# A four-stage layer pair on one core: 36 score groups instead of 40 in the second attention, and loads issued in the stage in front

## The chip, the cores and the metric

One core of a Trainium2 chip runs the whole program. TensorE (PE) multiplies, VectorE (DVE), ScalarE (ACT) and GpSimd (POOL) work on what it leaves in PSUM and on SBUF, and SyncE (SP) issues the transfers, which 16 DMA engines carry. The metric is the time of one execution on the device in microseconds, the median of several; lower is better. The profile is of one execution more, and its times are from the start of that execution's span.

## The reference

Two layers over x of 4 x 2048 tokens and 256 features. What is computed, cut to what matters:

```python
xn = layernorm(x)
r, i = sigmoid(xn@Wa + ba), sigmoid(xn@Wx + bx)                       # recurrence over the tokens
at = sigmoid(Lam) * exp(-r*log(8));  y = scan(at, sqrt(1-at*at)*i*xn)
top_vals, top_idx = top_k(softmax(mean_t(xn@Wr + br)), 4)             # 4 of 16 heads for each batch
Q, K, V = (heads(xn@W + b)[top_idx] * g for W, b in (q, k, v))        # 64 wide
x = x + y + softmax(Q @ K.T / 8) @ V  @ Wo + bo                       # full attention, 4 x 4 heads
xn = layernorm(x)
Q, K, V = (heads(xn@W + b) for W, b in (q, k, v))                     # 16 heads of 16
a = softmax(where(causal, Q @ K.T / 4, -1e10)) @ V @ W_o + b_o        # causal attention, 4 x 16 heads
prev = shift_by_one(xn);  xr, xk = mu_r*xn + (1-mu_r)*prev, mu_k*xn + (1-mu_k)*prev
out = x + a + sigmoid(xr@W_r.T) * (relu(xk@W_k.T)**2 @ W_v.T)
```

Several biases and weights are drawn much larger than the rest, so products that need it are made of two parts, a rounded one (hi) and the rest (lo).

## The kernel before

The program is a chain of functions, each a block of five instruction streams (one for each engine) with semaphores between them: recurrence and route (the first layer's scan, and the choice of four heads for each batch), project0, attend0, between, attend1, close. A stage begins when the one before it has ended on all engines. B = 4 batches, blocks of 512 tokens (BLOCK), QB = 4 of them in a batch, so 16 blocks of tokens (NBLK); tiles of P = 128; S = 4 tiles in a block; C = 2 halves of the 256 features. `pipelined` writes a body out for the first and last steps and as a loop of `unroll` steps between; `at(d)` is the step d ahead. `straight` writes all of them out.

**project0** projects the block of tokens on the four chosen heads of the batch. On SyncE, 24 transfers bring the weights and biases of the four heads of a batch (6 a head; `weights`), and for each block it stores qk_hi and qk_lo (two transfers of 512 KB each) and v. ScalarE rounds the weights to w_hi at the first block of a batch (L579), VectorE makes w_lo (L602). There is one buffer of w_hi and w_lo, so both wait for the last product of the batch before. ScalarE then makes hi from the product and VectorE lo (L590, L619).

**attend0** works in 8 units of two heads; a unit has four query blocks. `load` on SyncE brings q_hi, k_hi, q_lo, k_lo (1 MB each) and v (1 MB) four blocks ahead, the first ones at the head of the stage. For each query block, a coarse product of q_hi and k_hi (L787) gives the maxima that VectorE reads (L911); transposed and sent back by a little transfer they are a row of minus the maximum. Then for 16 key tiles the full score is the sum of four products (L777), ScalarE takes the exponential (L862), PE multiplies with v (L800), and GpSimd adds up 12 of 16 tiles of exponentials (L888), 22 additions a block; VectorE adds the other four.

**between** multiplies with Wo, adds and normalises, projects for the second layer, and does the feed-forward part, 16 blocks. Its 14 weight transfers and the first blocks of x, o0 and y0 are issued at its head, and TensorE, GpSimd and VectorE wait for all of the weights. It also loads the first unit of attend1 into `first_qs`, `first_ks`, `first_v`.

**attend1** has 16 units of four heads. A unit is a list of 40 groups (q, kt): the score of key tile kt against query block q, for kt up to the diagonal. A group is four score tiles, one a head, up to 512 columns wide; of the four key tiles on the diagonal of a block, three are narrower (384, 256 and 128 columns). A score tile (L1567) goes to one of three PSUM banks, ScalarE takes the exponential (L1617) into a ring of 16 tiles, GpSimd zeroes the upper triangle of a 128x128 square of each diagonal tile (L1652), and four products with the values (L1580) sum to `pv_ps`. The row with minus the maximum of each query is not known from the scores themselves: it comes from 80 *pairs* in a unit. A pair is the product of a query tile with up to 512 keys for two heads (L1539), a mask product on the diagonal (L1545), and a reduction by VectorE (L1670, a tile of 128x2xwidth). Two pairs stand in each group; they run LEAD = 44 pairs, 22 groups, ahead of the groups that use them. After the last pair of a query block the maxima are reduced again, transposed by a *ride* in some pair's bank ("peak"), cast to `row`, and sent by four transfers of 2 KB into the 49th row of qs (L1512, issued by SyncE after that ride has been read). The first score of a query block waits for them (`row_in`). "Turn" rides transpose a finished block of output, which VectorE scales and SyncE stores (L1517).

The order on each engine is written out by the loop over groups, on PE:

```python
for g in range(NG):
    work = {n % 2: (s, t, n, rides) for s, t, n, rides in pairs_at(at, g)}
    score(before_, g_, G1 - 1); score(cur, g, 0)
    for half in range(2):
        if half in work: pair(*work[half])
    for h in range(1, G1 - 1): score(cur, g, h)
    pv(before_, g_)
```

On SyncE a unit begins with `load` of the next (L1394, L1395: 12 transfers of 256 KB and the values, 1 MB), as soon as the last values product of the unit before is done; then come the rides of each group in order. The load is waited for by the first pair of the next unit.

**close** multiplies o1 with W_o and adds base, block by block, each loaded three blocks ahead.

## Time and profile before

| | us |
|---|---|
| median of 3 runs (lowest, highest) | 4072.14 (4066.33, 4074.34) |
| the profiled execution | 4065.21 |
| its span | 4063.5, mean granted clock 0.921 |
| PE busy | 3718.5 (92%) |
| DVE busy | 2932.3 (72%) |
| ACT busy | 2279.0 (56%) |
| POOL busy | 1501.6 (37%) |
| DMA moved | 314.66 MB, 77 GB/s |

A row of a timeline has the start, the duration, the engine, the line and operation with what it writes and reads, and in square brackets how long the engine was idle before it and what ended that. SPq is SyncE's queue. A row of windows has the stretch and its length, then busy time and (in brackets) instructions of PE, PE's weight load, DVE, ACT and POOL, the granted clock, the busy share of the DMA engines and GB/s. A row of groups of instructions has busy us and mean ns of one, then the idle time before them; a row of waits the us in total, the times and the longest.

### The profile page before, as it was taken

To read this page: it belongs to the slowest core of one execution; us is meant where nothing else is said; L and a number is where in the kernel's file an instruction comes from. 1 tells how busy PE (TensorE), PEld (TensorE's weight loads), DVE (VectorE), ACT (ScalarE), POOL (GpSimd) and SP (SyncE) were. 2 spreads that over 40 slices of the span, in tenths; PEclk is the share of its full clock that TensorE was granted. 3 is DMA by queue.
4 is the path that set the end of the run, shared out by engine and by line. 5 is a ranking of instruction groups with operands and counts; after the bars stand their busy time and mean duration, and the time that the engine had idled before them with its cause. 6 is when DMAs were issued, how large, how long until landed. Compare 5 with 4: busy or idle time off the path is not lost. (4 is left out here: it accounts for less than half of the span.)

```text
span 4063.5 us, 78472 instructions
## 1 busy us (share of the span) xinstructions
PE 3718.5 (92%) x24368; PEld 2039.4 (50%) x24368; DVE 2932.3 (72%) x4028; ACT 2279.0 (56%) x4283; POOL 1501.6 (37%) x1862
## 2 busy tenths in 40 slices
PE   6758599999999999979996999999999999999997
PEld 3457255555555555457774444444444444444436
DVE  7745688888878788447775888887778787878832
ACT  7833154554545455534441677776667676767761
POOL 1100277777777777844441111111111111111110
PEclk9979699999999999979996899999999998989978
DMA  4348201101101010046665233333333333222107
GB/s 130 119 158 294 108 6 61 61 7 61 58 10 58 9 61 7 9 156 213 209 208 116 38 48 48 47 48 49 48 49 47 49 49 46 39 39 44 31 6 252
DMA packets 261024, 314.66 MB, mean 77 GB/s; under 512 B 65914, under 2 KB 209402, under 8 KB 248314
## 3 DMA queue, kind: packets, MB, share of 16 engines
q1 hardware_dynamic: 260602, 309.43, 29.5%
q8 instruction: 216, 3.54, 0.4%
q14 instruction: 206, 1.69, 0.2%
HBM read 166.11 MB, written 134.22 MB: 74 GB/s over the span
## 5 line engine op out<-in xcount | busy, mean ns | idle before, releaser
L1670 DVE TENSOR_REDUCE attend_part<-attend_item_ps 128x2 f32<-128x1024 f32 (+3 forms) x1280 | 1302.0, 1060 | 327.2 <-PE attend_item_ps L1539 231.2
L1617 ACT ACTIVATE attend_probs<-attend_score_ps 128x512 f32<-128x512 f32 (+3 forms) x2560 | 1195.0, 536 | 567.0 <-PE attend_score_ps L1567 550.8
L888 POOL TENSOR_TENSOR attend_sum_p<-attend_sum_p,attend_probs 128x512 f32<-128x512 f32 x640 | 886.5, 1413 | 234.2 <-ACT attend_probs L862 227.7
L862 ACT ACTIVATE attend_probs<-attend_score_ps,attend_scale_u 128x512 f32<-128x512 f32 x1024 | 625.2, 684 | 583.8 <-PE attend_score_ps L777 577.6
L1652 POOL TENSOR_SCALAR_AFFINE_SELECT attend_probs<-attend_probs 128x128 f32<-128x128 f32 x1024 | 290.2, 292 | 1479.4 <-ACT attend_probs L1617 1462.1
L911 DVE TENSOR_REDUCE attend_part<-attend_item_ps 128x1 f32<-128x512 f32 x1024 | 657.1, 685 | 123.8 <-PE attend_item_ps L787 119.0
L800 PE MATMUL attend_pv_ps<-attend_probs,attend_v 128*64 128x512 f32 x2048 | 469.0, 600 | 0.0
L1567 PE MATMUL attend_score_ps<-attend_qs,attend_ks 49*128 49x512 f32 (+3 forms) x1280 | 392.5, 479 | 15.2 <-ACT attend_probs L1617 13.9
L1567 PE MATMUL attend_score_ps<-first_qs,first_ks 49*128 49x512 f32 (+3 forms) x1280 | 382.7, 472 | 23.7 <-issue 16.4
L1567 PEld LDWEIGHTS attend_score_ps<-attend_qs,attend_ks 49*128 49x128 f32 x1280 | 185.3, 201 | 326.0 <-ACT attend_probs L1617 281.5
L1567 PEld LDWEIGHTS attend_score_ps<-first_qs,first_ks 49*128 49x128 f32 x1280 | 181.4, 199 | 317.5 <-ACT attend_probs L1617 279.2
L1580 PE MATMUL attend_pv_ps<-attend_probs,attend_v 128*32 128x512 f32 (+3 forms) x2560 | 330.9, 592 | 7.3 <-ACT attend_probs L1617 1.5
L1580 PE MATMUL attend_pv_ps<-attend_probs,first_v 128*32 128x512 f32 (+3 forms) x2560 | 324.3, 581 | 6.6 <-ACT attend_probs L1617 1.6
L787 PE MATMUL attend_item_ps<-attend_k_hi,attend_q_hi 64*128 64x512 f32 x1024 | 264.5, 481 | 55.7 <-DVE attend_part L911 28.6
L1539 PE MATMUL attend_item_ps<-first_ks,first_qs 48*128 48x512 f32 (+3 forms) x1280 | 265.4, 443 | 30.2 <-DVE attend_part L1670 21.5
L800 PEld LDWEIGHTS attend_pv_ps<-attend_probs,attend_v 128*64 128x64 f32 x2048 | 136.0, 137 | 252.9 <-issue 201.8
L1539 PE MATMUL attend_item_ps<-attend_ks,attend_qs 48*128 48x512 f32 (+3 forms) x1280 | 250.0, 416 | 11.4 <-DVE attend_part L1670 7.5
L777 PE MATMUL attend_score_ps<-attend_q_hi,attend_k_hi 64*128 64x512 f32 x1024 | 239.3, 446 | 6.5 <-ACT attend_probs L862 3.3
L777 PE MATMUL attend_score_ps<-attend_minus,attend_unit_row 64*128 64x512 f32 x1024 | 214.9, 401 | 0.0
L777 PE MATMUL attend_score_ps<-attend_q_hi,attend_k_lo 64*128 64x512 f32 x1024 | 213.9, 400 | 0.9 <-issue 0.9
L777 PE MATMUL attend_score_ps<-attend_q_lo,attend_k_hi 64*128 64x512 f32 x1024 | 213.1, 399 | 0.0
L787 PEld LDWEIGHTS attend_item_ps<-attend_k_hi,attend_q_hi 64*128 64x128 f32 x1024 | 120.9, 195 | 164.8 <-DVE attend_part L911 125.2
(213 smaller groups left out, 4808.7 us busy)
## 6 DMA issues: line engine op xcount, KB each, us to landing
qk_hi<-project_hi SPq DMA_DIRECT2D x32, 512.0 KB, 4.4
qk_lo<-project_lo SPq DMA_DIRECT2D x32, 512.0 KB, 5.6
attend_v<-v SPq DMA_DIRECT2D x16, 1024.0 KB, 19.2
parts<-between_hi SPq DMA_DIRECT2D x32, 512.0 KB, 3.6
parts<-between_lo SPq DMA_DIRECT2D x32, 512.0 KB, 4.0
v<-between_vs SPq DMA_DIRECT2D x64, 256.0 KB, 3.0
first_qs<-parts SPq DMA_DIRECT2D x48, 256.0 KB, 8.6
first_ks<-parts SPq DMA_DIRECT2D x48, 256.0 KB, 18.7
```

The source lines that it names most:

```text
L777: mm = e.matmul(score_ps[:, y % BANKS], lhs, rhs, start=(n == 0), stop=(n == 3))
L787: e.matmul(item_ps[:, slot], q_hi[rows, s.side, s.q * BLOCK + j * P:s.q * BLOCK + (j + 1) * P], k_hi[rows, s.side, kc * BLOCK:(kc + 1) * B ...
L800: mm = e.matmul(pv_ps[w * DH0:(w + 1) * DH0, :], v[:, s.side, x, w * DH0:(w + 1) * DH0], probs[:, x % RING, w], start=(x == 0), stop=(x == ...
L862: e.activation(probs[:, x % RING, w], score_ps[:, (x * W + w) % BANKS], ACT.Exp, scale=scale_u[:, s.side, w:w + 1]).then_inc(exp_done, 1)
L888: e.tensor_tensor(sum_p[:, s.slot, w], a, probs[:, x % RING, w], ALU.add).then_inc(added_p, 1)
L911: e.tensor_reduce(part[:, w, x // QB, x % QB:x % QB + 1], item_ps[:, slot], AX.X, ALU.max).then_inc(item_read, 1)
L1539: mm = e.matmul(bank[:, w, 0:width], qs[s.slot][rows, u_, tile:tile + P], ks[s.slot][rows, u_, kc * BLOCK:kc * BLOCK + width], start=True, ...
L1567: e.matmul(score_ps[:, x % BANKS, off:], ks[s.slot][rows, h // W, kt * P:(kt + 1) * P], qs[s.slot][rows, h // W, q * BLOCK + off:(q + 1) * ...
L1580: mm = e.matmul(pv_ps[h * HV:(h + 1) * HV, off:], v[s.slot][:, kt, h * HV:(h + 1) * HV], probs[:, (g * G1 + h) % RING, off:], start=(kt == ...
L1617: e.activation(probs[:, x % RING, off:], score_ps[:, x % BANKS, off:], ACT.Exp, scale=DH1 ** -0.5).then_inc(exp_done, 1)
L1652: e.affine_select(out=tile, in_=tile, compare_op=ALU.is_ge, fill=0.0, base=0, pattern=[[1, P]], channel_multiplier=-1).then_inc(masked, 1)
L1670: last = e.tensor_reduce(part[:, u_ * W:(u_ + 1) * W, j, kc], bank[:, :, 0:width], AX.X, ALU.max)
```

## The change

- *attend1, groups*: the list has 36 groups. The 384-column tile (kt = 4q+1) and the 128-column tile (kt = 4q+3) of a query block are one group and share each bank: one exponential of 512 columns for both, two pieces of score and of values product. The 256-column tile stays a group.
- *attend1, pairs*: 72 instead of 80. The diagonal tiles j = 2 (384 columns) and j = 0 (128) share an item bank (two reductions in one pair); the rides for "peak" and "turn" have new places, always in a pair of 256 columns: the peak of block 2 in group 0, that of block 3 in group 21, of block 0 in group 0 of the next unit, of block 1 in group 3. LEAD stays 44.
- *attend1, order*: pieces of neighbouring score tiles are interleaved (`scores`); only the values product waits for the values (`v_in`).
- *close* gets W_o and base (16 blocks of 512 KB) from `load_last`, one block in group 24 of each unit of attend1.
- *between* gets its weights and the first two blocks of x, o0 and y0 from `load_middle`, issued by SyncE in the third block from the end of attend0.
- *attend0* gets its first unit (now 3 MB) from project0, after block 8 of 16. The store is qk0 and v0 in full precision, and ScalarE rounds (8 copies of 512 columns a unit, in the block three ahead) and GpSimd subtracts in place (8 a unit, in the blocks one and two ahead).
- *project0* stores q and k unsplit: ScalarE makes the even, VectorE the odd two of four; three transfers a block instead of five. w_hi and w_lo have two buffers and are made at the end of the last block of a batch. Half of the first weights are issued by ScalarE. All blocks are written out.

```diff
 # attend1
-    GROUPS = [(q, kt) for q in range(QB) for kt in range(S * (q + 1))]
+    for q in range(QB):
+        GROUPS += [(q, [Piece(kt, 0, 0, BLOCK)]) for kt in range(S * q + 1)]
+        GROUPS += [(q, [Piece(S * q + 1, P, P, 3 * P), Piece(S * q + 3, 3 * P, 0, P)]), (q, [Piece(S * q + 2, 2 * P, 2 * P, 2 * P)])]
-    PAIRS = [(q, j, u, kc) for q in range(QB) for j in range(S) for u in range(U) for kc in range(q + 1)]
+    RIDES_OF = {0: (0, 3), 1: (3, 5), 2: (3, 5), 3: (3, 8)}
+    for q in range(QB):
+        rest = [(u, [Tile(j, kc, 0, BLOCK)]) for j in range(S) for u in range(U) for kc in range(q)]
+        rest += [(u, [Tile(S - 1, q, 0, BLOCK)]) for u in range(U)]
+        rest += [(u, [Tile(2, q, 0, 3 * P), Tile(0, q, 3 * P, P)]) for u in range(U)]
+        for u, place in enumerate(RIDES_OF[q]):
+            rest.insert(place, (u, [Tile(1, q, 0, 2 * P)]))
+        PAIRS += [(q, u, tiles) for u, tiles in rest]
...
+    PEAK_RIDE = [ride(q + 1, 0) for q in range(QB - 1)] + [NP + ride(0, 1)]
+    TURN_RIDE = [NP + ride(0, 0), NP + ride(1, 1), NP + ride(2, 1), NP + ride(3, 1)]
...
                 for g in range(NG):
+                    if g == LOAD_LAST_AT and at(0) is not None:
+                        load_last(e, at(0).t)
...
+            def scores(heads):
+                left = [list(GROUPS[g][1]) for _, g, _ in heads]
+                while any(left):
+                    for i, (s, g, h) in enumerate(heads):
+                        if not left[i] or (len(left[i]) == 1 and any(left[:i])):
+                            continue
...
+                        kt, off, pos, width = left[i].pop(0)
+                        rows = slice(h % W * HALF, h % W * HALF + R + 1)
+                        mm = e.matmul(score_ps[:, x % BANKS, pos:pos + width], ks[s.slot][rows, h // W, kt * P:(kt + 1) * P],
+                                      qs[s.slot][rows, h // W, q * BLOCK + off:q * BLOCK + off + width], start=True, stop=True)
+                        if not left[i]:
+                            mm.then_inc(scores_ready, 1)
...
-                            e.activation(probs[:, x % RING, off:], score_ps[:, x % BANKS, off:], ACT.Exp,
+                            e.activation(probs[:, x % RING, columns_of(g)], score_ps[:, x % BANKS, columns_of(g)], ACT.Exp,
...
 # project0
-            weights(0, range(K0))
-            pipelined(e, NBLK, 4, body)
+                    if s.t == 2 * QB:
+                        for slot in range(2):
+                            e.wait_ge(stored[slot], 16 * STORES * QB // 2)
+                        load_heads(e, 0, 0, k_first, q_first, v_first, qk0, v0, unit_in[0])
+            weights(e, 0, (0, 1))
+            straight(NBLK, body, ahead=1, behind=1)
...
+            e.wait_ge(picks_in, 16)        # ScalarE
+            weights(e, 0, (2, 3))
+            split(0)
+            straight(NBLK, body, ahead=1, behind=0)
...
 # attend0, ScalarE and GpSimd
+                    if ahead is not None and ahead.q == 0 and x % 2 == 0:
...
+                        e.activation(hi[ahead.side][:, cols], raw[ahead.side][:, cols].bitcast(F32), ACT.Copy).then_inc(rounded, 1)
...
+                        e.tensor_tensor(tile, tile.bitcast(F32), hi[unit.side][:, n * BLOCK:(n + 1) * BLOCK].bitcast(F32),
+                                        ALU.subtract).then_inc(rest, 1)
...
+                if at(0) is not None and isinstance(at(0).t, int) and at(0).t == n_blocks - 3:
+                    for slot in range(2):
+                        e.wait_ge(out_stored[slot], 16 * QB)
+                    load_middle(e)
...
 # close
-                    wait(e, total_ready, s.t - 3)
-                    e.dma_start(bin_[:, s.place], at_step(base_v, s.t)).then_inc(block_in[s.place], 16)
...
-                e.tensor_tensor(total[:, s.slot], y_ps[:, s.slot], bin_[:, s.place], ALU.add).then_inc(total_ready, 1)
+                e.tensor_tensor(total[:, s.slot], y_ps[:, s.slot], base[:, s.t] if isinstance(s.t, int) else base[:, bass.ds(s.t, 1)].squeeze(1), ALU.add).then_inc(total_ready, 1)
```

## Rows read from the trace of the kernel before

**Rows 1.** Busy time of each engine, clock and DMA in each stage, of the windows.

```profile
214.80:408.50 193.70, 144.21 (x768) 123.91 (x768) 93.47 (x116) 65.75 (x92) 0.00 (x0) 0.85 0.67 236
408.50:1737.00 1328.50, 1264.82 (x7840) 710.95 (x7840) 1016.17 (x1495) 644.33 (x1056) 969.09 (x706) 0.95 0.12 39
1737.00:2190.00 453.00, 401.87 (x1932) 320.00 (x1932) 284.91 (x484) 172.64 (x244) 201.54 (x98) 0.94 0.64 198
2190.00:3972.00 1782.00, 1686.38 (x12928) 742.10 (x12928) 1365.97 (x1601) 1218.02 (x2624) 297.17 (x1026) 0.90 0.28 42
3972.00:4063.40 91.40, 73.95 (x384) 63.53 (x384) 19.59 (x16) 16.37 (x16) 0.00 (x0) 0.91 0.85 280
```

**Rows 2.** Timeline of ScalarE where the first and the last unit start.

```profile
2239.71 0.60 ACT L1617 ACTIVATE attend_probs<-attend_score_ps 128x512 f32<-128x512 f32 x1 [55.75 <-PE attend_score_ps L1567]
...
3848.25 1.70 ACT L1617 ACTIVATE attend_probs<-attend_score_ps 128x512 f32<-128x512 f32 x3 [0.71 <-PE attend_score_ps L1567]
```

**Rows 3.** Timeline of TensorE, values products around the narrow groups of a query block.

```profile
2832.31 1.06 PE L1580 MATMUL attend_pv_ps<-attend_probs,attend_v 128*32 128x512 f32 x8
...
2834.78 0.85 PE L1580 MATMUL attend_pv_ps<-attend_probs,attend_v 128*32 128x384 f32 x8
...
2836.87 0.64 PE L1580 MATMUL attend_pv_ps<-attend_probs,attend_v 128*32 128x256 f32 x8
...
2838.75 0.42 PE L1580 MATMUL attend_pv_ps<-attend_probs,attend_v 128*32 128x128 f32 x8
...
2841.07 1.07 PE L1580 MATMUL attend_pv_ps<-attend_probs,attend_v 128*32 128x512 f32 x8
...
2843.67 1.06 PE L1580 MATMUL attend_pv_ps<-attend_probs,attend_v 128*32 128x512 f32 x8
```

**Rows 4.** Groups of instructions by form, units 3 and 4, VectorE's reductions.

```profile
L1670 DVE TENSOR_REDUCE attend_part<-attend_item_ps 128x2 f32<-128x1024 f32 x112 | 133.2, 1221 | 32.5 <-PE attend_item_ps L1539 29.2 <-PE attend_item_ps L1545 2.7
...
L1670 DVE TENSOR_REDUCE attend_part<-attend_item_ps 128x2 f32<-128x256 f32 x16 | 6.7, 418 | 1.3 <-PE attend_item_ps L1555 1.3
```

**Rows 5.** Timeline of SyncE's queue at the start of unit 6.

```profile
2880.17 3.04 SPq L1394 DMA_DIRECT2D attend_qs<-parts  x6
...
2887.94 0.36 SPq L1395 DMA_DIRECT2D attend_v<-v  x1
2888.45 2.44 SPq L1512 DMA_DIRECT2D first_qs<-attend_row  x4
```

**Rows 6.** Transfers by kind (KB, us to landing), and TensorE's timeline in unit 6.

```profile
first_v<-v SPq DMA_DIRECT2D x8, 1024.0 KB, 24.3
...
2912.35 0.79 PE L1567 MATMUL attend_score_ps<-first_qs,first_ks 49*128 49x512 f32 x1 [4.45 <-DMA first_qs<-attend_row]
```

**Rows 7.** Windows of unit 6, before and behind that stand's start.

```profile
2878.70:2909.20 30.50, 26.93 (x238) 12.14 (x235) 26.63 (x32) 21.54 (x50) 9.10 (x32) 1.00 0.94 124
2909.20:2922.90 13.70, 10.55 (x51) 4.65 (x51) 6.80 (x6) 6.51 (x12) 0.00 (x0) 0.50 0.17 54
```

**Rows 8.** Timeline of TensorE where the loop of attend1 turns.

```profile
2988.91 0.47 PE L1567 MATMUL attend_score_ps<-first_qs,first_ks 49*128 49x128 f32 x1 [3.25 <-issue]
```

**Rows 9.** Waits in project0.

```profile
PE project_qk_ps L500 <- DVE project_w_lo L602: 48.2, 4, 28.5
```

**Rows 10.** Timeline of SyncE's queue, first and last of 24 weight transfers.

```profile
217.31 0.45 SPq L516 DMA_DIRECT2D project_stage<-in_L_ffn_Wq  x1
...
233.41 0.45 SPq L522 DMA_DIRECT2D project_stage_bias_v<-in_L_ffn_bv  x1
```

**Rows 11.** Timeline of TensorE, first instruction of attend0.

```profile
426.35 0.79 PE L787 MATMUL attend_item_ps<-attend_k_hi,attend_q_hi 64*128 64x512 f32 x2 [24.55 <-DMA attend_v<-v]
```

**Rows 12.** Groups by form in attend0, GpSimd's additions.

```profile
L888 POOL TENSOR_TENSOR attend_sum_p<-attend_sum_p,attend_probs 128x512 f32<-128x512 f32 x640 | 886.5, 1413 | 234.2 <-ACT attend_probs L862 227.7 <-POOL attend_sum_p L888 0.6
```

**Rows 13.** Timeline of TensorE, first instruction of between.

```profile
1746.21 0.90 PE L1106 MATMUL between_turn_ps<-program_ident,between_hi 128*128 128x128 f32 x3 [15.00 <-DMA between_bias_v<-in_L_attn_b_v]
```

**Rows 14.** Waits in close.

```profile
PE close_turn_ps L1749 <- DMA close_bin<-base: 13.7, 7, 10.0
```

465 lines of the change are left out of this document (258 added, 207 removed).

## The prediction

> **What bounds the kernel now.** I read four views in this order. First a table by stage, cut where the work of one function ends and that of the next begins [rows 1]. The stages run one after another, so the time is their sum, and what counts is how far a stage is from its busiest engine. In four of the five stages shown TensorE (PE) is that engine: 1264.8 of 1328.5 us in the first attention, 401.9 of 453 in the middle, 1686.4 of 1782 in the second attention, 74 of 91.4 in the close. In the projection it works 144.2 of 193.7 us, at a mean granted clock of 0.85, so that stage waits.
>
> The second attention has 44% of the span, so I looked at it closest. Its unit is four heads. The first exponential of the first unit is at 2239.71 and that of the last at 3848.25 [rows 2]: 1608.5/15 = 107.2 us a unit. Inside a unit ScalarE, VectorE and PE hand a group of four score tiles round, and the values product (L1580) marks the rhythm: 2.60 us between two full groups, 2.47 for the step into the 384-column group, 2.09 and 1.88 for the next two, 2.32 into the next block's first [rows 3]. So a narrow group costs nearly a full one: a 128-column one moves a quarter of the columns in 72% of the time. VectorE reduces two item tiles of 2x512 in each group, 2x1.22 = 2.44 us [rows 4], so it is within 7% of the rhythm. ScalarE is busy for 1218 of 1782 us and has room [rows 1].
>
> Third, SyncE's queue and what arrives by it. In unit 6 the load of the next unit is issued from 2880.17, its values (1 MB) at 2887.94, and the four little rows with the maxima of query block 2 at 2888.45, behind them [rows 5]. The values take 24.3 us to land; PE stood 4.45 us at 2912.35 for these rows, 24.4 us after the values' issue [rows 6]. The rows therefore land with the end of the load, about 33 us after the unit's start. The fourth view shows what follows: PE's clock is 1.00 until 2909.2, and 0.50 for the next 13.7 us [rows 7].
>
> **Second attention.** *Groups.* 40 become 36 in a unit: the 384- and the 128-column group of each block share a bank, the 256-column group stays alone. Today a unit by the rhythm alone is 28x2.60 + 4x(2.47+2.09+1.88) = 98.6 us. A composite group has the exponentials and reductions of a full one and more of PE: its values product is 0.85+0.42 = 1.27 us where a full one takes 1.06 [rows 3]. Bounds 2.47 (the 384 group) and 3.1 (full plus 0.2 each for products and scores); I take 2.8. The 256 group now meets two wide reductions, 2.44; bounds 2.09 and 2.8, taken 2.5. New unit: 28x2.60 + 4x5.3 = 94.0, that is -4.6.
>
> *Maxima pairs.* 80 become 72, still two in a group, over the same columns and the same 80 reductions. Each group therefore carries more of VectorE's work. Reductions last 0.418 us for 2x128 and 1.221 for 2x512 [rows 4], so 0.15 plus 0.268 for each 128 columns. A few groups with three reductions go to 2.9: +0.6 a unit. The 44 pairs ahead of the first group hold 164 such column blocks in 50 reductions instead of 140 in 44: 51.5 us instead of 44.1, so the lead-in grows by 7, once (PE idles in it, so nothing hides this; the 55.75 us in which ScalarE waits for its first tile are this lead-in [rows 2]).
>
> *The row.* Block 2 starts with group 10 instead of 12. By the rhythm group 10 is reached after six full groups and two pairs of narrow ones, 6x2.60 + 2x5.3 = 26.2 us from the start. The rows still stand behind the 4 MB load, whose size and place are unchanged, and land at about 33. PE waits 6.8 us there, where before it had a spare microsecond. Behind the waiting score on PE stand the pairs, so VectorE stops too, and the maxima for the next unit come as much later; nobody waits for those before group 36. From group 10 on there are 26 groups: 22x2.60 + 2x5.3 + 0.6 = 68.4. So 33 + 68.4 = 101.4, plus what the half clock after the stand costs: 0 to 2.9 (in unit 6, 13.7 us at 0.50 less 4.45 of waiting held 9.3 us of work, at full speed about 6.4 by the rhythm). I take 1.1: half-speed stretches at a unit's start, which today are paid (107.2 - 98.6 leaves 8.6 us a unit for clock and loop), lie in the shadow of the wait. The loop's turn, a stand of 3.25 us at 2988.91 for instruction issue [rows 8], comes once in two units and stays: about 1.9 a unit with what it drags. New unit 102.5 + 1.9 = 104.4, against 107.2: -2.8, times 15 = -42.
>
> The last unit has no pairs and no load behind it: -5. Splitting off the semaphore of the values and the extra loads of the close (512 KB in group 24 of a unit, when the queue is otherwise empty) I cost at nothing; they hide behind PE, which has no transfer due for ten groups. Selects on GpSimd are the same 64. Stage: -42 + 7 - 5 = -40.
>
> The Trainium skill (TensorE: Matmul & The Clock Gate, HAM oscillation) says that a kernel in which PE idles between bursts for a transfer keeps paying the cold clock on top of the wait. The trace agrees at one place, the 0.50 behind 2909.2 [rows 7]. By that rule each unit would pay the 2.9 in full and the stage would give about -13; that is close to rival B.
>
> **Projection.** PE waits for w_lo four times, 48.2 us, the first 28.5 [rows 9]. (a) The 24 weight transfers of the first batch are issued by SyncE from 217.31 to 233.41 [rows 10]; half now go by ScalarE's queue, which saves at most 8 us; ScalarE also has to split the weights behind its own issues: taken -5.3, bounds 0 and -8. The skill (DMA: Bandwidth & Descriptors, Issuing engines are not separate DMA queues) allows this and no more: only issue time is saved. (b) The other three waits are 19.7 us. With two weight buffers and the split a block early the loading leaves them; the VectorE part of the split stays in front of the next block's x_lo, three subtractions of 512 columns, by the size of VectorE's operations above 0.69 each [rows 4], so 2.1 a time: -13.4 (bounds -8, -19.7). (c) These stands pull the clock to 0.85; half of what 0.93 would give on 144 us is -6 (bounds 0, -12). (d) Three stores of 512 KB instead of five a block end it 1 sooner. The loads of the first attention unit (3 MB) are now issued after block 8, in a stage whose DMA engines are 0.67 busy, with the stores fallen by 40%: hidden, and if not, up to +5. Sum -26, bounds -5 to -41.
>
> **First attention.** It starts after a stand of 24.55 us for its load [rows 11]. Now the load is there, but eight roundings of 512 columns by ScalarE, 0.6 each as an exponential of that size [rows 2], come first: 426.35 becomes about 413: -13 (bounds -8, -20). In the steady part each unit adds 8 ScalarE copies and 8 GpSimd subtracts. PE bounds with 95%. ScalarE has 644 of 1328 us, so its 37 us more hide. GpSimd's adds are 22 a block (640 of one form [rows 12] and 64 of another in 32 blocks), 22x1.41 = 31 of 41 us; four subtracts in two of four blocks at 1.41 make 36.6, still under 41: 0, bounds -2 and +10. Loading 3 MB instead of 5 is hidden either way. The 20 loads of the middle in block n-3 delay SyncE some 10 us; the row needed a block later covers it.
>
> **Middle.** PE stands 15.0 us until 1746.21 for weights [rows 13]; these are now resident, what remains is the change of stage and the first sums: -10 (bounds -3, -15).
>
> **Close.** PE's stands for base are 13.7 us, of which the longest, at the start, 10.0 [rows 14]. Base and W_o are resident now and the stage reads a third less; its first o block still has to be fetched after the last store, so 6 of the 10 stay. -4 there, -3 for the other stands, -1 at the end: -8 (bounds -3, -14).
>
> **Sum.** -40 - 26 - 13 - 10 - 8 = -97. The profiled execution took 4065.2 us (span 4063.5): it becomes 3968. The median of the runs shown, 4072.1, is 7 above it, so I forecast 3975. A difference under 0.2% (8 us) can't be told from none.
>
> **Rivals.** *A: the row isn't late.* If transfers don't stand in line behind the load (its 16 engines take descriptors of several at a time) or the load runs faster, the 4.6 us come in full and part of the time at half clock with them. For it: only one unit shows the wait. Against: that wait ended within 0.2 us of the landing of the values. 15x-4.6 - 5 + 7 = -67, sum -124: 3948; with half of the 6.7 us a unit that clock and loop cost beyond the 1.9, 3898. Chance 0.20.
> *B: wait and clock eat the saving.* Unit 101.4 + 2.9 and half-speed stretches after group 10 as today: no gain a unit. Stage about +2, sum -55: 4017. For it [rows 7]; against, half-speed stretches at the start are covered by the wait. Chance 0.18.
> *C, slower: GpSimd becomes the first attention's bound.* A block has 10 us of room there for four subtracts beyond the adds, 2.5 each. To undo 97 us in the 16 blocks with subtracts they must last (10+6.1)/4 = 4.0 each; above this the kernel is slower. At 5.0 us they cost 16x(20-10) = 160, less the 97: 4135. Against it: the add of the same size is 1.41 and the same reading of two operands. Chance 0.03.
> *D: the moves do nothing and B holds besides* (each transfer is waited for in its new place): 4062 to 4080. Chance 0.03.
>
> **How the numbers follow.** Main case 0.56, its own range 3950 to 4000. Range 3885 to 4030: down through A, with its lower part, up through B; outside are C, D, and the tails of A and B, about 0.14. Faster by over 0.2%: main, A, B, and little of D: 0.94. Same 0.025, slower 0.035.
>
> **What would show it.** In the changed profile PE should stand some 5 to 7 us in each unit at group 10, ended by the row's transfer, and the unit be 104.4 us; without that stand A is right. Clock after the stand tells B. The step over a composite group should be 2.8 and over a 256 group 2.5; the lead-in 7 longer. The projection's later stands for w_lo should be near 2 us and its stage near 168; PE's first work in the first attention about 13 us nearer to the stage's start, GpSimd's subtracts near 1.4. I would be wrong by most where groups go another way: 0.2 us on each of 576 groups is 115 us.

## The result, and the profile after

The changed kernel takes 4028.6 us (median of 4, 4026.4 to 4034.6) against 4071.6 of the kernel before: ratio 0.990, 95% interval 0.988 to 0.992, that is 43 us faster. The forecast was 3975, 97 us faster. Faster was right and 4028.6 lies just inside the range (its upper end is 4030), but less than half of the gain came.

The profiled execution took 4034.6 us, span 4032.9: 6 us above the median, so the tables below add up to -31 and not to -43. First the windows by stage, columns as in [rows 1]:

```profile
218.30:396.30 178.00, 143.85 (x768) 123.58 (x768) 71.17 (x84) 45.06 (x61) 0.00 (x0) 0.88 0.52 181
396.30:1711.30 1315.00, 1264.89 (x7840) 711.49 (x7841) 1035.63 (x1495) 675.34 (x1120) 1045.13 (x769) 0.96 0.09 29
1711.30:2155.50 444.20, 401.84 (x1932) 320.30 (x1932) 285.07 (x484) 172.67 (x244) 203.30 (x101) 0.95 0.62 192
2155.50:3952.00 1796.50, 1622.72 (x12928) 721.79 (x12928) 1358.53 (x1601) 1202.17 (x2368) 284.38 (x1026) 0.89 0.30 46
3952.00:4032.90 80.90, 72.15 (x384) 64.25 (x384) 19.60 (x16) 16.39 (x16) 0.00 (x0) 0.94 0.66 208
```

| stage | before | after | measured | forecast |
|---|---|---|---|---|
| recurrence and route | 214.8 | 218.3 | +3.5 | 0 |
| project0 | 193.7 | 178.0 | -15.7 | -26 |
| attend0 | 1326.1 | 1315.0 | -11.1 | -13 |
| between | 457.7 | 444.2 | -13.5 | -10 |
| attend1 | 1782.2 | 1796.6 | +14.4 | -40 |
| close | 89.1 | 80.8 | -8.3 | -8 |

(Here each stage runs from its first instruction to the first of the next one, so it differs by a few us from the windows.) The first attention, the middle and the close came within 4 us of the forecast, the projection fell 10 us short. Recurrence and route, untouched, show 203.9 us instead of 200.4 for the recurrence also in a later profile of a kernel that has all other stages as before (e14), so those 3.5 are from one execution to the next. The second attention is where the forecast failed, by 54 us, in a stage whose PE is busy for 64 us less (1622.7 against 1686.4) and which still takes longer.

ScalarE's first exponential of the first and of the last unit, to be set against [rows 2]:

```profile
2207.79 0.60 ACT L1710 ACTIVATE attend_probs<-attend_score_ps 128x512 f32<-128x512 f32 x1 [60.49 <-PE attend_score_ps L1661]
...
3828.56 0.88 ACT L1710 ACTIVATE attend_probs<-attend_score_ps 128x256 f32<-128x256 f32 x2 [1.23 <-PE attend_score_ps L1661]
```

(3828.8 is the last unit's, the second of the pair. Units are numbered from 0; a *stand* is a stretch in which PE is idle; a *plain* unit is one that does not follow a turn of the loop.) A unit is 1621.0/15 = 108.1 us, where it was 107.2. The lead-in grew by 4.8 us, and the last unit up to the start of the close fell by 2.9. Around a block's narrow groups the values products stand like this, against [rows 3]:

```profile
2483.98 1.06 PE L1677 MATMUL attend_pv_ps<-attend_probs,first_v 128*32 128x512 f32 x8
...
2486.96 1.07 PE L1677 MATMUL attend_pv_ps<-attend_probs,first_v 128*32 128x384 f32 x16 [0.41 <-ACT attend_probs L1710]
...
2489.37 0.64 PE L1677 MATMUL attend_pv_ps<-attend_probs,first_v 128*32 128x256 f32 x8
...
2491.99 1.07 PE L1677 MATMUL attend_pv_ps<-attend_probs,first_v 128*32 128x512 f32 x8
```

2.98 us into the composite group, 2.41 into the 256-column one, 2.62 into the next block. The two new groups take 5.4 us together, where 5.3 was reckoned. What did not go away is in SyncE's queue and in PE's wait in unit 2, which began at 2420.7 (against [rows 5] and [rows 6]):

```profile
2422.14 2.68 SPq L1460 DMA_DIRECT2D attend_qs<-parts  x6
...
2427.66 0.42 SPq L1461 DMA_DIRECT2D attend_v<-v  x1
2428.12 2.43 SPq L1600 DMA_DIRECT2D first_qs<-attend_row  x4
```

```profile
2453.28 0.79 PE L1661 MATMUL attend_score_ps<-first_qs,first_ks 49*128 49x512 f32 x1 [6.37 <-DMA first_qs<-attend_row]
```

The rows of query block 2 are again issued behind the load's values, 7.4 us after the unit's start, and are there at 32.6. PE arrives 6.4 us too early. These are the windows of this unit, cut at the stand's start, at its end and where the clock is back, against [rows 7]:

```profile
2420.70:2446.80 26.10, 24.48 (x200) 11.19 (x199) 23.24 (x24) 20.15 (x42) 8.59 (x32) 1.00 0.96 116
2446.80:2455.00 8.20, 1.83 (x8) 1.16 (x7) 0.46 (x1) 0.98 (x3) 0.29 (x1) 0.67 0.64 163
2455.00:2466.00 11.00, 11.00 (x57) 4.10 (x58) 6.61 (x6) 6.06 (x12) 0.00 (x0) 0.50 0.01 1
2466.00:2528.70 62.70, 60.70 (x556) 27.49 (x554) 54.65 (x70) 47.95 (x95) 8.34 (x31) 1.00 0.06 16
```

Before the stand the clock is 1.00. Behind it PE is busy for all of 11.0 us at 0.50, and groups 10 to 13 last 3.93, 3.59, 4.56 and 3.32 us from one first exponential to the next, instead of the 2.69, 2.49, 2.61 and 2.86 of a kernel without the stand (e1, below): 4.7 us lost. In the median over units 1 to 14 it is 3.3, in the mean over all 15 it is 3.0. The waits of the stage for such rows, in both slots of the queries (total, times, longest):

```profile
PE attend_score_ps L1661 <- DMA first_qs<-attend_row: 48.5, 7, 7.5
...
PE attend_score_ps L1661 <- DMA attend_qs<-attend_row: 27.0, 7, 7.0
```

75.5 us in 14 stands, one in each of units 1 to 14, all at group 10. Behind a turn of the loop they are shorter, 0.2 to 3.8 us.

The other stages, in the order of [rows 9 to 14]: PE's first product of the projection:

```profile
235.51 0.79 PE L502 MATMUL project_qk_ps<-project_x_hi,project_w_hi 128*128 128x512 f32 x1 [22.63 <-DVE project_x_lo L627]
```

SyncE's queue after block 8:

```profile
323.78 0.37 SPq L652 DMA_DIRECT2D unit_k_lo<-qk  x1
324.51 0.49 SPq L652 DMA_DIRECT2D unit_q_lo<-qk  x1
325.05 0.63 SPq L653 DMA_DIRECT2D unit_v<-v  x1
326.53 5.76 SPq L513 DMA_DIRECT2D project_stage<-in_L_ffn_Wq  x1
```

and the waits for w_lo (us in total, times, the longest):

```profile
PE project_qk_ps L502 <- DVE project_w_lo L614: 10.4, 2, 8.3
```

The start is 17.2 us behind the stage's (23.0 before). One long stand remains, 8.3 us: the transfer of the first weight of batch 3 hung 5.8 us in the queue behind the 3 MB for the first attention. The first attention's first product, and by groups of instructions GpSimd's additions and subtracts:

```profile
400.68 0.80 PE L820 MATMUL attend_item_ps<-attend_k_hi,attend_q_hi 64*128 64x512 f32 x2 [8.82 <-ACT attend_q_hi L892]
```

```profile
L927 POOL TENSOR_TENSOR attend_sum_p<-attend_sum_p,attend_probs 128x512 f32<-128x512 f32 x640 | 881.2, 1406 | 176.4 <-ACT attend_probs L901 172.2 <-POOL attend_sum_p L927 1.1
...
L936 POOL TENSOR_TENSOR attend_q_lo<-attend_q_lo,attend_q_hi 128x512 fp32r<-128x512 f32 x16 | 22.3, 1397 | 0.0
```

PE's first product comes 4.4 us after the stage's start, after ScalarE's eight roundings. A subtract of GpSimd lasts 1.40, as an addition. Then the middle's first product, and a row of the waits in the close:

```profile
1711.32 1.09 PE L1172 MATMUL between_turn_ps<-program_ident,middle_hi 128*128 128x128 f32 x4 [3.39 <-PEq L719]
```

```profile
PE close_turn_ps L1852 <- DMA close_oin<-o: 7.4, 1, 7.4
```

The middle's stand of 15.0 us is 3.4, the close's waits of 13.7 are one of 7.4.

### The profile page after: what moved, and what is told of

Read it like the earlier page. It is cut to its first block and busy times, and to the rows that moved or that the text cites. A ratio compares the mean times of both kernels' runs of the same rounds, so it can differ in the third digit from the quotient of the medians.

```text
span 4032.9 us, 76777 instructions
## 1 busy us (share of the span) xinstructions
PE 3656.3 (91%) x24368; PEld 2022.6 (50%) x24368; DVE 2921.4 (72%) x3996; ACT 2273.8 (56%) x4059; POOL 1566.6 (39%) x1926
## 5 line engine op out<-in xcount | busy, mean ns | idle before, releaser
L1710 ACT ACTIVATE attend_probs<-attend_score_ps 128x512 f32<-128x512 f32 (+1 forms) x2304 | 1178.0, 574 | 596.8 <-PE attend_score_ps L1661 581.3
L1742 POOL TENSOR_SCALAR_AFFINE_SELECT attend_probs<-attend_probs 128x128 f32<-128x128 f32 x1024 | 277.4, 295 | 1506.2 <-ACT attend_probs L1710 1502.6
L1661 PE MATMUL attend_score_ps<-first_qs,first_ks 49*128 49x512 f32 (+3 forms) x1280 | 336.2, 453 | 64.3 <-DMA first_qs<-attend_row 48.5
L1661 PE MATMUL attend_score_ps<-attend_qs,attend_ks 49*128 49x512 f32 (+3 forms) x1280 | 357.4, 472 | 36.1 <-DMA attend_qs<-attend_row 27.0
L1661 PEld LDWEIGHTS attend_score_ps<-first_qs,first_ks 49*128 49x128 f32 x1280 | 167.8, 195 | 323.4 <-ACT attend_probs L1710 240.8
L1677 PE MATMUL attend_pv_ps<-attend_probs,first_v 128*32 128x512 f32 (+3 forms) x2560 | 312.5, 571 | 13.5 <-POOL attend_probs L1742 7.5
L1627 PE MATMUL attend_item_ps<-attend_ks,attend_qs 48*128 48x512 f32 (+3 forms) x1280 | 264.0, 433 | 15.3 <-DVE attend_part L1760 12.5
L833 PE MATMUL attend_pv_ps<-attend_probs,unit_v 128*64 128x512 f32 x1024 | 234.2, 599 | 0.0
L833 PE MATMUL attend_pv_ps<-attend_probs,attend_v 128*64 128x512 f32 x1024 | 233.8, 598 | 0.0
L1627 PEld LDWEIGHTS attend_item_ps<-first_ks,first_qs 48*128 48x128 f32 x1280 | 147.2, 206 | 100.3 <-DVE attend_part L1760 73.9
L1627 PEld LDWEIGHTS attend_item_ps<-attend_ks,attend_qs 48*128 48x128 f32 x1280 | 145.2, 201 | 67.8 <-DVE attend_part L1760 51.2
```

The source lines that it names most:

```text
L833: mm = e.matmul(pv_ps[w * DH0:(w + 1) * DH0, :], v[s.side][:, x, w * DH0:(w + 1) * DH0], probs[:, x % RING, w], start=(x == 0), stop=(x == ...
L1627: mm = e.matmul(bank[:, w, pos:pos + width], qs[s.slot][rows, u_, tile:tile + P], ks[s.slot][rows, u_, kc * BLOCK:kc * BLOCK + width], sta ...
L1661: mm = e.matmul(score_ps[:, x % BANKS, pos:pos + width], ks[s.slot][rows, h // W, kt * P:(kt + 1) * P], qs[s.slot][rows, h // W, q * BLOCK ...
L1677: mm = e.matmul(pv_ps[h * HV:(h + 1) * HV, off:off + width], v[s.slot][:, kt, h * HV:(h + 1) * HV], probs[:, (g * G1 + h) % RING, pos:pos ...
L1710: e.activation(probs[:, x % RING, columns_of(g)], score_ps[:, x % BANKS, columns_of(g)], ACT.Exp, scale=DH1 ** -0.5).then_inc(exp_done, 1)
L1742: e.affine_select(out=tile, in_=tile, compare_op=ALU.is_ge, fill=0.0, base=0, pattern=[[1, P]], channel_multiplier=-1).then_inc(masked, 1)
```

## The experiments

Each kernel is compared with the changed one (4028.6) or with the rows-first one (3894.6); "the changed kernel" is meant where no other is named. The numbers are medians. The kernel before, run beside them, was at 4071.6 to 4075.7.

**e1, rows first.** In attend1's SyncE stream the load moves behind the rides of group 0:

```diff
-                if at(1) is not None and not (isinstance(at(1).t, int) and at(1).t == 0):
-                    load(at(1))
                 for g in range(NG):
...
...
+                    if g == 0 and at(1) is not None and not (isinstance(at(1).t, int) and at(1).t == 0):
+                        load(at(1))
```

> Edit: in attend1 SyncE issues the load of the next unit behind the rides of group 0, so that the four rows of query block 2 go ahead of its 4 MB. Theory 'row': the changed kernel loses about 7.5 us a unit in the stand at group 10 and 3 to 4 more in the half clock behind it. Both go: unit from 108.1 to about 97 to 99 us, kernel 135 to 165 us faster than the changed one, 3865 to 3895. Rival 'VectorE': the groups with three reductions and the composite ones set the pace and the stand only takes their slack: the unit stays above 104, kernel 3970 to 4030. Rival 'clock anyway': the stand goes but half clock comes at the unit's start instead, as in unit 11 of the changed kernel: unit 102 to 103, kernel 3940 to 3955.

Measured: 3894.6, 134 us faster than the changed kernel (0.956 of before, interval 0.954 to 0.958). The mean unit is 98.7 us. No wait for a block-2 row is in the trace. The way to group 10 is 27.4 us in the mean instead of 33.8, and groups 10 to 35 take 71.3 instead of 74.3, which together is the 9.4 us a unit. The plain unit 2 looks like this in windows:

```profile
2402.30:2428.50 26.20, 24.60 (x203) 11.41 (x204) 23.24 (x24) 20.12 (x43) 8.54 (x32) 1.00 0.83 103
2428.50:2436.00 7.50, 6.96 (x59) 2.86 (x56) 6.77 (x6) 6.55 (x13) 0.29 (x1) 1.00 0.95 187
2436.00:2498.40 62.40, 60.43 (x556) 27.22 (x552) 54.88 (x71) 48.03 (x94) 8.30 (x31) 1.00 0.08 21
```

The clock stays at 1.00 through the whole unit, which lasts 96.1 us, and the load runs beside it (DMA share 0.83 and 0.95 in the first two windows). VectorE as a rival falls, and so does half clock at the unit's start, except in unit 0 and behind the loop's turn. Four transfers of 2 KB sent ahead of 4 MB are worth three times what the whole change gained.

**e3, only the values behind the rows.**

```diff
-    e.dma_start(v[:], at_step(v1, t)).then_inc(v_arrived, 16)       # in load
...
+                        e.dma_start(v[s.slot][:], at_step(v1, s.t)).then_inc(v_in[s.slot], 16)
```

> Edit: only the 1 MB of values is issued behind the rides of group 0; the 12 transfers of 256 KB stay ahead of the rows. Theory 'row', with transfers served in the order of issue: the rows land with the end of the 12, near 28 us after the unit's start instead of 34, so the stand at group 10 shrinks from 7.5 to 1 or 2 us and may not drop the clock: kernel 60 to 140 us faster than the changed one. If the wait were not for what stands ahead in the line, nothing changes: 4028.

Measured: 3981.5, -47. The waits for rows:

```profile
PE attend_score_ps L1665 <- DMA first_qs<-attend_row: 27.9, 7, 4.2
...
PE attend_score_ps L1665 <- DMA attend_qs<-attend_row: 10.2, 6, 4.4
```

13 stands of 2.9 us in the mean instead of 14 of 5.4. So it is the place in the line that counts, and the 3 MB of queries and keys ahead are enough to be late. This stand of up to 4.4 us dropped the clock just as the long one: the two groups behind it still last 3.98 and 3.59. The expected 60 us at least did not come for that reason, and since the stands were 2.9 us and not 1 or 2: the rows are there some 30 us after the unit's start, where 28 was expected.

**e2 and e6, the old lists.** Both have 40 groups and 80 pairs in the changed program; e6 also has the load behind the rides of group 3, where the old lists send block 2's rows.

```diff
-        GROUPS += [(q, [Piece(kt, 0, 0, BLOCK)]) for kt in range(S * q + 1)]
-        GROUPS += [(q, [Piece(S * q + 1, P, P, 3 * P), Piece(S * q + 3, 3 * P, 0, P)]), (q, [Piece(S * q + 2, 2 * P, 2 * P, 2 * P)])]
+        GROUPS += [(q, [Piece(kt, off, off, BLOCK - off)]) for kt in range(S * (q + 1)) for off in (max(0, kt - S * q) * P,)]
...
+    PAIRS = [(q, u, [Tile(j, kc, 0, BLOCK if kc < q else (j + 1) * P)]) for q in range(QB) for j in range(S)
+             for u in range(U) for kc in range(q + 1)]
```

> Edit: attend1 has the lists of before (40 groups, 80 pairs, its rides), all else is as changed. By the two traces the second attention alone lost 14 us and the rest gained 45. Theory 'row': the second attention is back at 1782 us, kernel about 14 us faster than the changed one, 4014, with hardly any stand for rows. Rival: the extra transfers of base and the late wait for values cost something too, then it stays near 4028.

> Edit: the lists of before (40 groups, 80 pairs) and the load of the next unit behind the rides of group 3, so the rows of block 2 go first there as well. Theory 'row': before had about 1 us to spare at this place, so little changes against the old lists with the load in front, 0 to -25 us, about 4000. The difference to the new lists with the rows first is what the groups and pairs themselves are worth: by the rhythm 15 x 4.6 less 1.5 us a unit for groups with three reductions, some 45 to 70 us. Rival 'clock': if the old lists gain much here, then queueing behind the load had already cost clock before.

Measured: e2 4028.6, the same as the changed kernel. As the program stands, the lists, which give the change its name, were worth nothing; all of the 43 us came from the other stages. The expected -14 missed: the old lists' unit is 107.8 in the new program. e6: 3992.7 (3970.6 to 4015.8, the widest scatter of all), so the old lists gain 36 by the order, where 0 to 25 was expected, and the new ones 134. The 36 are not the waits for rows: e2's trace has only 8.6 us of them. With the rows first the new lists are worth 98 us, which is more than the 45 to 70 expected. The mean unit of e6 is 105.5 us against 98.7, of which the rhythm explains 4.6. The rest goes with the clock. Units 4, 8 and 12 of e6 start at half clock (4.46, 3.00 and 2.55 us for groups 1 to 3, which last 2.77, 2.10 and 1.99 at full clock), and ten others have a group of 4.0 to 6.7 us further in. The units of e1 start at half clock only behind a turn of the loop and in unit 0. Why the old lists lose the clock there, with no wait for a row, no run shows.

**e14, the one line in the kernel before.** The edit of e1 with group 3, in the old program.

> Edit against the kernel before: only the load of the next unit is issued behind the rides of group 3, so that the rows of query block 2 go first; lists, loads of the other stages and all else as before. In the new program the same edit took the old lists from 4028.6 to 3992.7. Theory 'queue': this line alone gives most of what the whole change gave, -25 to -40 us: 4033 to 4048. Rival: before had its microsecond to spare, and the 36 us in the new program were due to its loads of base: within 8 us of 4074.

Measured: 4055.1 against 4075.7 (ratio 0.995, 0.993 to 0.997): -21, a little less than the theory's least, and clear of the rival. Two of its units, in windows:

```profile
2349.20:2450.00 100.80, 96.74 (x812) 43.11 (x812) 85.16 (x100) 75.86 (x165) 18.20 (x64) 1.00 0.32 48
2450.00:2550.70 100.70, 96.70 (x812) 42.95 (x810) 85.18 (x100) 75.88 (x165) 18.19 (x64) 1.00 0.32 49
```

A unit of the old lists at full clock is 100.8 and 100.7 us; in e1 it is 96.1. The difference, 4.6, is the saving by the rhythm that the prediction gave to the groups.

How the one line saves 21 us is another matter. The trace of the kernel before has only two stands for rows, 1.2 and 4.4 us. These are windows from the first exponential of unit 0 to that of the last unit, in the order before, e14, the changed kernel, e6, e1:

```profile
2239.70:3848.20 1608.50, 1540.53 (x12109) 685.19 (x12109) 1280.94 (x1498) 1141.57 (x2459) 272.02 (x960) 0.92 0.30 45
2242.40:3828.00 1585.60, 1515.01 (x12110) 674.05 (x12112) 1279.80 (x1498) 1141.40 (x2460) 273.64 (x960) 0.94 0.31 47
2207.80:3828.80 1621.00, 1474.49 (x12106) 663.51 (x12106) 1274.15 (x1499) 1127.41 (x2219) 259.85 (x959) 0.91 0.31 49
2200.60:3783.60 1583.00, 1509.30 (x12109) 667.46 (x12110) 1279.55 (x1498) 1140.01 (x2459) 272.04 (x960) 0.95 0.33 52
2205.40:3686.00 1480.60, 1401.96 (x12106) 631.17 (x12106) 1273.00 (x1499) 1124.62 (x2220) 258.11 (x959) 0.98 0.35 55
```

By the trace's record of the clock, 253, 182, 283, 147 and 68 us of them are at half clock. So e14 gains mostly in the clock. Seven units of the kernel before (2, 3, 4, 8, 10, 12, 14) have 17.1 us of half clock from about 2.5 us after their start, with no wait for a row; in e14 units 2, 8 and 12 start without it, and unit 3 has 3.4 us of it. Why the place of the load does this stays open.

**e11 and e13, PE kept busy in the stand.** Load and rows as in the changed kernel; ahead of its wait PE multiplies 24 and 60 item tiles that nobody reads (the output is unchanged).

```diff
+                            if g == FIRST[2] and h == 0 and not (isinstance(s.t, int) and s.t == units - 1):
+                                e.wait_ge(item_read, s.t * NP + 2 * g + LEAD)
+                                for n in range(24):        # 60 in e13
+                                    some = slice(n % W * HALF, n % W * HALF + R)
+                                    e.matmul(item_ps[:, 0, n % W], qs[s.slot][some, 0, 0:P], ks[s.slot][some, 0, 0:BLOCK],
+                                             start=True, stop=True)
```

> Edit against the changed kernel: ahead of its wait for the rows of query block 2, PE multiplies 24 item tiles of 512 columns (some 6 us) whose result nobody reads; the load and the rows stay where they are, the output is the same. The rows come no sooner, so the step over group 9 keeps its 9.7 us, but PE is busy in it. Theory 'clock': the three groups behind it, 3.99, 3.59 and 3.50 us, fall to the 2.69, 2.49 and 2.61 of the rows-first kernel: 3.3 us a unit, -50 us, 3980. Rival 'catching up': these groups are slow since PE, VectorE and ScalarE work off what was held up; then they stay, and the kernel is at 4028 or a little above.

> Edit against the changed kernel: as the fill before, with 60 products instead of 24. 24 lasted 3.0 us and left a stand of 3.5 to 4.1 us, after which PE still ran at half clock for two groups; 60 last 7.5 us and cover all of the wait for the rows. Theory 'clock': the two groups of 3.99 and 3.59 us behind it fall to 2.7 and 2.5, 2.4 us a unit against the kernel with 24 and 3.3 against the changed one, less up to 1 us where the fill overruns the rows: 3985 to 4000. Rival 'catching up': the groups stay slow however busy PE was, and the kernel is at 4020 to 4035.

Measured: e11 4019.7, -9. The fill took only 3.0 us, and 3.5 us of the stand were left. Windows of its fill, of the rest of the stand, and of what follows:

```profile
2448.40:2451.40 3.00, 2.98 (x25) 2.27 (x24) 0.00 (x0) 0.39 (x1) 0.29 (x1) 1.00 0.89 123
2451.40:2454.90 3.50, 0.03 (x2) 0.03 (x2) 0.00 (x0) 0.00 (x0) 0.00 (x0) 0.74 0.77 276
2454.90:2462.00 7.10, 7.10 (x33) 2.99 (x33) 4.71 (x4) 4.24 (x8) 0.00 (x0) 0.50 0.01 1
```

So it did not tell the theories apart: the groups stayed at 3.92 and 3.59. e13: 4009.5, -19 (interval of its ratio to before 0.982 to 0.988). The fill, and what follows:

```profile
2451.10:2458.30 7.20, 7.20 (x65) 5.93 (x66) 0.00 (x0) 0.38 (x1) 0.29 (x1) 1.00 0.79 189
2458.30:2466.30 8.00, 7.37 (x71) 3.19 (x67) 6.98 (x6) 6.77 (x13) 0.00 (x0) 1.00 0.00 0
```

With PE busy throughout the wait, the clock stays at 1.00 and the three groups behind last 2.68, 2.67 and 2.61. So they were slow for the clock alone, and "catching up" falls. Plain units are 103 to 104 us instead of 106 to 108. The kernel won less than the 3.3 us a unit promise, since in the units behind a turn, which came late to the rows anyway, the fill costs as much as it saves (104.3 to 106.2 us there, 102.6 to 107.1 without it), and since unit 0, where no row was late, grows from 105.7 to 111.5 us.

**e4 and e9, fewer turns of the loop.** With rows first, attend1's loop body holds four units (e4) or there is no loop (e9).

```diff
-            pipelined(e, units, 2, body)
+            pipelined(e, units, 4, body)            # e4
+            straight(units, body, ahead=1, behind=1)    # e9
```

> Edit: the load behind the rows of block 2, and the loop of attend1 written out for four units instead of two, so that it turns two times where it turned six. By the trace of the rows-first kernel a turn costs 5.4 us in the last group and some 2.5 us of half clock behind it. Theory 'turn': 4 fewer turns give about -30 us against rows first, 3865. Rival: the stand is for fetching new instructions wherever they are first run, not for the turn; then nothing changes, 3890 to 3900.

> Edit: rows first, and attend1's 16 units all written out, no loop. With the loop over four units it was 3868.7, over two 3894.6. Theory 'turn': no turns at all, 15 to 20 us below the four-unit loop, 3850. Rival 'code': a stand comes wherever instructions are run for the first time, for the long straight code more often than in the loop, and the kernel is at 3870 to 3900.

Measured: e4 3868.7 (3857.1 to 3881.5), -26 against rows first; e9 3866.2 (3857.1 to 3872.5), the same as e4 within their scatter. In e9's profile 14 of 15 units are 96.1 to 96.5 and the mean is 96.6, in e4's 97.5: the turns are gone, but the medians show no more gain. The profile of e9 is of its fastest execution (3857.1) and that of e4 of its slowest (3881.5), so the two profiles overstate the difference; whether the straight code loses something elsewhere is not shown.

**e7, another order of pairs.** With rows first, full, composite, full, composite at the end of each block:

```diff
-        rest += [(u, [Tile(S - 1, q, 0, BLOCK)]) for u in range(U)]
-        rest += [(u, [Tile(2, q, 0, 3 * P), Tile(0, q, 3 * P, P)]) for u in range(U)]
+        for u in range(U):
+            rest += [(u, [Tile(S - 1, q, 0, BLOCK)]), (u, [Tile(2, q, 0, 3 * P), Tile(0, q, 3 * P, P)])]
```

> Edit: rows first, and in the order of pairs the two composite ones of a block no longer follow each other: full, composite, full, composite. In the rows-first kernel six groups a unit last 2.83 to 3.01 us where the rhythm is 2.61. Theory 'VectorE': they are those in which VectorE has two composite pairs (2x1.37 us) or a turn beside two wide ones; spreading the composites takes 0.25 us from some four groups of a unit: -10 to -20 us against rows first, 3875 to 3885. Rival: the groups are slow for PE's pieces, then nothing changes.

Measured: 3898.0 against 3894.6, no gain: a miss. The groups of 2.86 fell to 2.67, but their neighbours rose (2.67 to 2.84, 2.61 to 2.67), a plain unit is 95.7 instead of 96.1.

**e8, a fill in the last unit.** With rows first; two full pairs a group on PE that nobody reads (output unchanged).

```diff
+                    if cur is not None and isinstance(cur.t, int) and cur.t == units - 1 and 2 * g + LEAD >= NP:
+                        e.wait_ge(item_read, units * NP + len([n for n in AFTER_LAST if n <= 2 * g + 1 + LEAD - NP]))
+                        for side_ in range(2):
+                            for w in (1, 0):
+                                rows = slice(w * HALF, w * HALF + R)
+                                e.matmul(item_ps[:, side_, w], qs[cur.slot][rows, 0, 0:P], ks[cur.slot][rows, 0, 0:BLOCK],
+                                         start=True, stop=True)
```

> Edit: rows first, and in the last unit, which has no pairs, PE multiplies two full pairs in every group whose result nobody reads (the output is the same). In the rows-first kernel the last unit's groups go from 2.6 to 4.07 us, with the clock at half. Theory 'clock': the fill keeps the clock up, 15 groups at 2.6 instead of 4.07: -15 to -22 us, 3875. Rival: the last unit is slow for its own chain, then the fill costs 0 to +5.

Measured: 3886.7 against 3894.6, -8, less than the 15 to 22 expected; by the profiles the stage is 16 us shorter. From its first exponential to its last the last unit takes 98.0 us instead of 119.6, and the 15 units ahead, which the edit does not touch, together 6 more. The second part of the last unit without the fill (e1) and with it:

```profile
3739.00:3812.00 73.00, 63.50 (x246) 19.14 (x238) 1.49 (x6) 34.36 (x69) 7.18 (x27) 0.50 0.05 13
```

```profile
3740.00:3790.00 50.00, 47.59 (x328) 20.32 (x328) 1.49 (x6) 38.03 (x76) 7.19 (x27) 1.00 0.06 17
```

So more work, at 1.00, is done sooner than less work at 0.50.

**e5, attend0's first load three blocks later.**

```diff
-                    if s.t == 2 * QB:
+                    if s.t == 3 * QB - 1:
```

> Edit against the changed kernel: project0 issues the 3 MB of attend0's first unit after block 11, not after block 8. In the changed kernel PE stands 8.3 us for the weights of batch 3, whose first issue hangs 5.8 us behind this load; the other batches stand 2.1 or less. Theory 'queue': that stand falls to about 2 us and the clock behind it stays up: -6 to -10 us, 4020. Rival: with the load later attend0 waits for it at its start, and nothing is gained, 4028.

Measured: 4020.5, -8. Its six executions lie between 4015.7 and 4037.9 and overlap those of the changed kernel, so the stage's own figures decide. The waits for w_lo beyond the start:

```profile
PE project_qk_ps L502 <- DVE project_w_lo L614: 2.1, 1, 2.1
```

8.3 + 2.1 us became 2.1, and the projection 170.5 us instead of 178.0. The first attention does not wait for its load instead: it takes 1314.2 us, and 1315.0 in the changed kernel.

**e10 and e12, together.** e10 has the edits of e1, e4, e8 and e5; e12 those of e1, e9, e8 and e5.

> Edit: rows first, four units in the loop of attend1, filling products in the last unit, and attend0's first unit loaded after block 11. If the four gains add (134, 26, 8, 8 us from the changed kernel's 4028.6): 3853. If the long loop body already takes what the fill gives: 3860.

> Edit: rows first, attend1 all written out, filling products in the last unit, attend0's first unit loaded after block 11. With the loop over four units this was 3845.3. If fewer stands for issue count: 3835. If the long straight code only moves the stands, as rows first showed (3866.2 straight, 3868.7 with four): 3840 to 3850.

Measured: e10 3845.3 (ratio to before 0.943, 0.940 to 0.947), e12 3836.8 (0.942, 0.940 to 0.944). The gains of e1, e4 or e9, e8 and e5 add, and somewhat more: their sum would give 3853 for e10 and 3850 for e12. That the straight code is better here by 8 us, where e9 and e4 were alike, also speaks for the first of the two expectations of e12. e12 is 237 us faster than the kernel before and 192 faster than the changed one.

## Why the prediction was wrong

That the kernel is faster at all is due to the four other changed stages, -48.6 us together. The second attention was to bring 40 of the 97 us and came out 14 slower, and the result lies in the range only because the range had taken in rival B.

*The row: right.* Stand at group 10, ended by the row's transfer, 5 to 7 us: measured 6.4 in unit 2 and 5.4 in the mean of 14. There PE reaches group 10 after 26.2 us (26.2 forecast), the row is there at 32.6 (33).

*The cost behind the row: the step that failed.* The prediction took 1.1 us a unit for half clock, with 0 and 2.9 as bounds, and argued that "half-speed stretches at a unit's start, which today are paid" would "lie in the shadow of the wait". In most units there was nothing in that shadow: the new lists keep the clock at 1.00 up to the stand (window 2420.70). Only behind a turn of the loop was there something: unit 11 ran slow ahead of group 10, stood there for 0.2 us and is, with 102.6 us, the shortest of all. The half clock did not go, it moved behind the stand: 283 us in the 15 units, against 253 before. Groups 10 to 13 lose 3.0 us in the mean and up to 4.7, as e13 shows by taking the loss away with the stand's idleness alone. The row that should have told it was on hand: unit 6 of before had half clock for 13.7 us behind a stand of only 4.45 [rows 7]. The Trainium skill's rule (TensorE: Matmul & The Clock Gate, HAM oscillation: a PE that idles between bursts pays the cold clock on top of the wait) pointed to it. By that rule the prediction reckoned -13 for the stage, which is nearer to the +14.4 than the -40. I gave rival B, with the same cost, 0.18. Rival B (4017) comes nearest to what happened, and the result is 12 us beyond it.

*The base it was set against.* The prediction said that before had "a spare microsecond" at this place. Two stands in 14 units bear that out. But by the prediction's own rhythm the old lists reach query block 2 after 6x2.60 + 2x6.44 = 28.5 us, 4.5 ahead of the row. In seven units it was half clock at the start that made PE late enough, and unit 6, which started at 1.00, stood. So before already paid at this place, with a stand or with half clock.

*The groups: right in the rhythm.* 4.6 us forecast, 4.6 measured at full clock (e14 against e1). But they come out only where the row is first. In the changed kernel the four groups less merely bring PE to the row sooner. With the row first they are worth 98 us, as the units also keep the clock up (0.98 in e1, 0.95 in e6).

*Groups with three reductions.* 0.6 a unit was taken. In e1's trace six or seven groups a unit last 2.8 to 3.0 us instead of 2.61, and groups 10 to 35 sum to 69.3 to 69.7 us outside the turns instead of 68.4: some 1.1 more. *Lead-in* +4.8 (7), *last unit* -2.9 (-5). *Turn:* a last group of 8.0 to 8.7 us instead of 2.6, five times: 1.9 a unit in the mean, as taken.

So a unit, in means over the 15: 33.8 us to the first exponential of group 10 (33 forecast), 71.3 for groups 10 to 35 with the turn, as in e1 (70.3), and 3.0 for the clock behind the stand (1.1). That is 108.1 instead of 104.4, and half of the difference is the clock.

*Projection.* -26 forecast, -15.7 measured. The start came (-5.8 against -5.3) and two of three later stands went to 2.1 or less. The third stayed at 8.3, for the load that was costed as "hidden, and if not, up to +5": the prediction looked at the DMA engines' share, and what came late was the weights' issue in the queue behind the load. That is 7.5 us by e5's profile; the other 3 of the 10 missing are not assigned. *First attention:* -11.1 against -13, the subtracts at 1.40 us in GpSimd's spare time; rival C fell. *Middle* -13.5 (-10) and *close* -8.3 (-8) as forecast.

## What to carry to other kernels

A small transfer that something waits for soon has to be issued ahead of the large one that is needed late; where it isn't, every saving ahead of the wait is handed to the wait. Before a saving is counted, look for the next fixed arrival time in the same round and reckon the round from there. And a stand of PE costs itself and the half clock behind it: here 2 to 5 us for 3 to 7 us of standing, which work that nobody reads can save where the wait itself can't be moved (e13).

## What was not expected of the hardware

- The clock was lost in a stand of 3.5 us (e11: 0.74 in the stand, 0.50 for 7.1 us behind it) as in one of 7, and kept with 7.2 us of products that nobody read (e13).
- In the last unit 2.6 us groups go to 4.07 when the pairs are over (0.50 from 3739 to 3812 in e1), and adding products brings them back to 1.00.
- Behind three transfers of 1 MB issued together the issue of the next, 64 KB, took 5.8 us (326.53), where such an issue takes 0.4 to 1.0 elsewhere in the stage. With the three moved (e5) the delay moved along: the next two issues behind them, two stores, lasted 6.6 us together.
